# Second attention stage of a fused vision tower: result scaling and two norms on ScalarE, adds of whole pairs on VectorE

### What is the reference?

```python
# end of the first mixture: sel are the two chosen experts' results
combined = jnp.einsum('bskd,bsk->bsd', sel, conf)
h = h + layer_norm(x + combined, out_g, out_b)
# second attention, on _layernorm(h)
embs = jax.nn.relu(x @ We1 + be1) @ We2 + be2
kq = jax.nn.relu(x @ Wk1 + bk1) @ Wk2 + bk2
A = jax.nn.softmax(Q @ K.T)
h = h + A @ embs
# second mixture, on _layernorm(h)
logits = x @ router_w + router_b
top_w, sel = jax.lax.top_k(logits, 2)
top_w = jax.nn.softmax(top_w)
```

### What was edited?

The combination of the expert results is split: ScalarE scales the results in place by the confidences (eight activations), and VectorE adds them with two adds of a whole pair. The two norms ahead of the transposes are written by ScalarE as `rs * x + off`, with `off = -mean * rs` made by one small VectorE operation. The confidences are written straight into their table, without a copy. All step times and the period are new, and waits are added where a buffer now has another reader or writer.

```diff
-PERIOD = 22
+PERIOD = 32.6
 ATTENTION_STEPS = (
-    (-72, ("fetch",)), (2, ("shift",)), (11, ("combine",)), (69, ("norm", 0, 0)), (80, ("residual", 0)), (91, ("residual", 1)),
-    (105, ("norm", 1, 0)), (123.5, ("norm", 1, 1)), (144.3, ("turn", 0)), (148, ("att_in", 0)), (149.3, ("att_in", 1)),
-    (152.8, ("att_in", 2)), (153, ("att_in", 3)), (161.5, ("att_kq",)), (164.4, ("att_v",)), (169.7, ("att_max", 0)),
-    (176.4, ("att_max", 1)), (184.6, ("att_out", 0)), (193.4, ("att_out", 1)), (209.2, ("norm", 2, 0)), (212, ("norm", 2, 1)),
-    (219.5, ("turn", 1)), (223.2, ("route", 0)), (233, ("route", 1)), (233.1, ("send",)))
+    (-20.7, ("fetch",)), (123.3, ("shift",)), (151.4, ("combine",)), (170.0, ("norm", 0, 0)), (238.2, ("residual", 0)),
+    (238.3, ("residual", 1)), (248.9, ("norm", 1, 0)), (260.3, ("norm", 1, 1)), (282.3, ("turn", 0)),
+    (291.9, ("att_in", 0)), (309.2, ("att_in", 1)), (310.7, ("att_in", 2)), (310.8, ("att_in", 3)), (315.8, ("att_kq",)),
+    (324.4, ("att_v",)), (333.4, ("att_max", 0)), (343.3, ("att_max", 1)), (347.7, ("att_out", 0)),
+    (369.2, ("att_out", 1)), (376.4, ("norm", 2, 0)), (389.8, ("norm", 2, 1)), (407.6, ("turn", 1)),
+    (408.6, ("route", 0)), (421.3, ("route", 1)), (424.9, ("send",)))
...
-            dve.tensor_scalar(p.conf[:, :, 0], p.gap_t[:, :], -0.5, 0.5, ALU.mult, ALU.add).then_inc(p.conf_done, 1)
-            dve.tensor_scalar(p.conf[:, :, 1], p.gap_t[:, :], 0.5, 0.5, ALU.mult, ALU.add).then_inc(p.conf_done, 1)
-            dve.wait_ge(p.conf_done, 2 * t + 2)
-            dve.tensor_copy(conf_all[:, bass.ts(pair, 8)], p.conf[:, :, :].rearrange("p c k -> p (c k)"))
+            conf = conf_all[:, bass.ts(pair, 8)].rearrange("p (c k) -> p c k", k=2)
+            dve.tensor_scalar(conf[:, :, 0], p.gap_t[:, :], -0.5, 0.5, ALU.mult, ALU.add)
+            dve.tensor_scalar(conf[:, :, 1], p.gap_t[:, :], 0.5, 0.5, ALU.mult, ALU.add)
...
 # TensorE, turn
                         pe.wait_ge(x_done[n], 4 * (p + 1))
+                        if n == 0 and p >= WAYS:
+                            pe.wait_ge(x_kept[1], p - WAYS + 1)
...
 # ScalarE
+                    def combine(p):
+                        a = slots[p % WAYS]
+                        act.wait_ge(loaded[p % WAYS], 64 * (p // WAYS + 1))
+                        for e in range(2):
+                            for c in range(4):
+                                at = 8 * p + 2 * c + e
+                                part = act.activation(a.back[:, e, c, :], a.back[:, e, c, :], ACT.Identity,
+                                                      scale=conf_all[:, at:at + 1])
+                            part.then_inc(shared_out, 1)
+
+                    def norm(p, n, part):
+                        a = slots[p % WAYS]
+                        if part == 0:
+                            return
+                        act.wait_ge(offset[n - 1], p + 1)
+                        if n == 1 and p >= WAYS:
+                            act.wait_ge(x_turn[0], p - WAYS + 1)
+                        if n == 2 and p >= WAYS:
+                            act.wait_ge(sent[p % WAYS], 128 * (p // WAYS))
+                        for c in range(4):
+                            keep((a.q_row, a.z_row)[n - 1][:, c, 0:D], (a.h1, a.h2)[n - 1][:, c, :], x_done[n - 1],
+                                 bias=a.off[n - 1][:, c:c + 1], scale=a.rs[n][:, c:c + 1])
...
 # VectorE, combine
-                        dve.wait_ge(loaded[p % WAYS], 64 * (p // WAYS + 1))
                         for e in range(2):
-                            for c in range(4):
-                                if e:
-                                    dve.wait_ge(joined, 8 * p + c + 1)
-                                at = 8 * p + 2 * c + e
-                                dve.scalar_tensor_tensor(out=a.sc[:, c, :], in0=a.back[:, e, c, :], scalar=conf_all[:, at:at + 1],
-                                                         in1=(a.s, a.sc)[e][:, c, :], op0=ALU.mult, op1=ALU.add)\
-                                    .then_inc(joined, 1)
+                            dve.wait_ge(shared_out, 2 * p + e + 1)
+                            if e:
+                                dve.wait_ge(joined, 2 * p + 1)
+                            dve.tensor_tensor(a.sc[:, :, :], (a.s, a.sc)[e][:, :, :], a.back[:, e, :, :], ALU.add)\
+                                .then_inc(joined, 1)
...
 # VectorE, norm, part 1
-                        for c in range(4):
-                            dve.tensor_scalar((a.q_row, a.z_row)[n - 1][:, c, 0:D], src[:, c, :], a.mv[n][:, c, 0:1], a.rs[n][:, c:c + 1],
-                                              ALU.subtract, ALU.mult).then_inc(x_done[n - 1], 1)
+                        dve.scalar_tensor_tensor(out=a.off[n - 1][:, :], in0=a.mv[n][:, :, 0], scalar=-1.0, in1=a.rs[n][:, :],
+                                                 op0=ALU.mult, op1=ALU.mult).then_inc(offset[n - 1], 1)
...
```

More of the change, by code:

```diff
@@ L194, in picker_buffers @@
     p.i8f, p.gap, p.gap_t = sb("i8f", [C, 4, 2]), sb("gap", [C, 4]), sb("gap_t", [C, 4])
-    p.conf = sb("conf", [C, 4, 2])
     p.hot, p.place = sb("hot", [C, 4, 2, EXPERTS]), sb("place", [C, 4, 2, EXPERTS])
@@ L204, in picker_semaphores @@
     first = [sem(n) for n in ("lg_mm", "lg_kept", "top_done", "gap_done", "idx_done", "idx_f")]
-    middle = [sem(n) for n in ("gap_tanh", "conf_done", "hot_done", "both_done", "counted", "rank_mm")]
+    middle = [sem(n) for n in ("gap_tanh", "hot_done", "both_done", "counted", "rank_mm")]
     last = [sem(n) for n in ("rank_done", "placed", "summed", "slot_done", "carried")]
@@ L208, in picker_semaphores @@
         p.lg_mm, p.lg_kept, p.top_done, p.gap_done, p.idx_done, p.idx_f = first
-        p.gap_tanh, p.conf_done, p.hot_done, p.both_done, p.counted, p.rank_mm = middle
+        p.gap_tanh, p.hot_done, p.both_done, p.counted, p.rank_mm = middle
         p.rank_done, p.placed, p.summed, p.slot_done, p.carried = last
@@ L1470, in make_slot @@
                 a.rec = sbb(f"rec{k}", [C, 4])
+                a.off = [sbb(f"off{k}_{n}", [C, 4]) for n in range(2)]
                 a.xt, a.yt = sbb(f"xt{k}", [D, N]), sbb(f"yt{k}", [D, N])
@@ L1482, in tower @@
             loaded, kept_rows, sent = ([sem(f"{n}{k}") for k in range(WAYS)] for n in ("loaded", "kept_rows", "sent"))
+            shared_out, offset = sem("shared_out"), [sem(f"offset{k}") for k in range(2)]
             joined, hb_done, h1b_done, scaled, h1_done, h2_done = (
@@ L1510, in fetch @@
                             sp.wait_ge(hb_done, p - WAYS + 1)
-                            sp.wait_ge(joined, 8 * (p - WAYS + 1))
+                            sp.wait_ge(joined, 2 * (p - WAYS + 1))
                         sp.dma_start(a.s[:, :, :].rearrange("p c d -> p (c d)"), x1_rows[rows_of(p), :]).then_inc(loaded[k], 16)
@@ L1618, in _, with keep @@
                 def _(act):
-                    def keep(dst, src, done, bias=0.0, func=ACT.Identity):
-                        act.activation(dst, src, func, bias=bias).then_inc(done, 1)
+                    def keep(dst, src, done, bias=0.0, func=ACT.Identity, scale=1.0):
+                        act.activation(dst, src, func, bias=bias, scale=scale).then_inc(done, 1)
+                    def combine(p):
[19 more added lines that the diff above has]
+                                 bias=a.off[n - 1][:, c:c + 1], scale=a.rs[n][:, c:c + 1])
                     def turn(p, n):
@@ L1655, in route @@
                             pick_tanh(act, pickers[p % WAYS], p)
-                    walk(order, {"turn": turn, "att_in": att_in, "att_kq": att_kq, "att_v": att_v, "att_out": att_out,
-                                 "route": route})
+                    walk(order, {"combine": combine, "norm": norm, "turn": turn, "att_in": att_in, "att_kq": att_kq,
+                                 "att_v": att_v, "att_out": att_out, "route": route})
                 @block.vector
@@ L1683, in norm @@
                         if part == 0:
-                            done, at = ((joined, 8 * p + 4), (h1_done, 4 * p), (h2_done, 4 * p))[n]
+                            if n == 0:
+                                dve.wait_ge(joined, 2 * p + 2)
                             for c in range(4):
-                                dve.wait_ge(done, at + c + 1)
+                                if n:
+                                    dve.wait_ge((h1_done, h2_done)[n - 1], 4 * p + c + 1)
                                 dve.bn_stats(a.bn6[n][:, c, :], src[:, c, :]).then_inc(bn[n], 1)
@@ L1713, in residual @@
                             dve.wait_ge(h1b_done, p - WAYS + 1)
+                            dve.wait_ge(x_done[0], 4 * (p - WAYS + 1))
                         for c in range(4):
@@ L1747, in att_out @@
                             dve.wait_ge(kept_rows[p % WAYS], 16 * (p // WAYS))
+                            dve.wait_ge(x_done[1], 4 * (p - WAYS + 1))
                         for c in range(4):
```

(1 more changed line is left out.)

### Where does the old version spend its time?

The page is one execution under the profiler, slowest core; times in us unless marked ns, Lnnn a source line. Parts: engine busy times, 40 slices in busy tenths (PEclk is TensorE's granted clock), DMA queues, the critical chain, the costliest instruction groups (busy, mean ns, idle before and its releaser), DMA issues. The chain is left out here.

```text
span 5622.4 us, 80653 instructions
## 1 busy us (share of the span) xinstructions
PE 4603.0 (82%) x29712; PEld 3109.0 (55%) x29712; DVE 3124.7 (56%) x8850; ACT 1592.9 (28%) x3262; POOL 1868.9 (33%) x1952
## 2 busy tenths in 40 slices
PE   4788988889898888988889898877779958786891
PEld 2455555555555455555555555554469946665781
DVE  2455545545555555555555554544334479996776
ACT  1222322223222222222223222221135522222440
POOL 1123222222222222222222322221145548777671
PEclk8778889777787878789797777876689979888995
DMA  7033140422404032240422304010035532211566
GB/s 179 8 83 78 22 89 7 89 52 48 90 7 89 11 85 56 44 89 7 89 38 61 85 13 89 7 23 7 5 123 169 167 107 80 71 45 42 180 199 212
DMA packets 248093, 413.74 MB, mean 74 GB/s; under 512 B 39852, under 2 KB 147262, under 8 KB 247678
## 3 DMA queue, kind: packets, MB, share of 16 engines
q1 hardware_dynamic: 193054, 337.64, 24.6%
q0 software_dynamic: 39168, 56.80, 3.2%
q10 hardware_dynamic: 15456, 13.76, 0.7%
HBM read 216.74 MB, written 191.24 MB: 73 GB/s over the span
## 5 line engine op out<-in xcount | busy, mean ns | idle before, releaser
L805 ACT ACTIVATE shared<-ps 99x396 f32<-99x396 f32 (+1 forms) x1472 | 664.9, 499 | 1275.5 <-PE ps L646 623.6
L1099 POOL TENSOR_TENSOR rs<-eps,neg_half 99x4 f32<-99x4 f32 (+1 forms) x224 | 374.8, 1673 | 1707.9 <-DVE eps L902 1707.8
L1256 POOL DMA_INDIRECT done_rows<-m_o,m_to_row x456 | 443.2, 972 | 288.5 <-DVE m_o L1425 167.1
L962 DVE TENSOR_REDUCE mp<-ps 99x4 f32<-99x788 f32 x512 | 472.3, 971 | 99.7 <-PE ps L646 97.9
L1313 PEld LDWEIGHTS ps<-m_wt,m_g 128*128 128x128 f32 x2736 | 370.5, 191 | 45.4 <-DVE m_g L1417 9.7
L1313 PE MATMUL ps<-m_wt,m_g 128*128 128x128 f32 x2736 | 378.4, 275 | 0.8 <-DVE m_g L1417 0.8
L1117 POOL TENSOR_TENSOR two_rs<-two_eps,neg_half 99x8 f32<-99x8 f32 x32 | 52.4, 1638 | 959.4 <-DVE two_eps L1069 959.4
L689 PE MATMUL ps<-shared,vp 98*32 98x198 f32 (+1 forms) x4096 | 345.5, 421 | 6.6 <-ACT shared L805 6.6
L335 POOL DMA_INDIRECT slot_rows<-xn_row,slot x256 | 255.5, 998 | 187.1 <-DVE slot L329 115.4
L646 PE MATMUL ps<-qst,kst 64*99 64x198 f32 x2048 | 290.7, 342 | 31.5 <-ACT shared L805 18.0
L646 PE MATMUL ps<-kst,qst 64*99 64x198 f32 x2048 | 240.8, 357 | 81.0 <-DVE mp L962 55.1
(11 more groups left out here) (271 smaller groups left out, 9372.0 us busy)
## 6 DMA issues: line engine op xcount, KB each, us to landing
slot_rows<-blank SPq DMA_DIRECT2D x240, 412.5 KB
img<-x_dram SPq DMA_DIRECT2D x192, 196.0 KB
img<-x_dram SPq DMA_DIRECT2D x192, 189.0 KB
m_wt<-WM_dram SPq DMA_DIRECT2D x57, 578.0 KB
m_xrow<-slot_rows SPq DMA_DIRECT2D x114, 264.0 KB, 3.8
m_wt<-WM_dram SPq DMA_DIRECT2D x57, 450.0 KB
b_back<-done_rows SPq DMA_DIRECT2D x64, 198.0 KB
c_back<-done_rows SPq DMA_DIRECT2D x64, 198.0 KB
```

The source lines that it names most:

```text
L805: act.activation(dst, src, func, bias=bias, scale=scale).then_inc(done, 1)
L962: dve.tensor_reduce(m, ps[0:C, at:at + 2, 0:2 * TP].rearrange("p n (h t) -> p n h t", h=2)[:, :, :, 0:T], AX.X, ALU.max, negate=True).then ...
L1099: pool.tensor_tensor(lane.rs[:, 0:4 * groups], lane.eps[:, 0:4 * groups], neg_half[:, 0:4 * groups], ALU.pow).then_inc(lane.rsqrt, 1)
L1256: pool.indirect_dma_start(done_rows, bass.IndirectOffsetOnAxis(ap=to_row[:, j, c:c + 1], axis=0), o[:, j % OUT_RING, c, :], None)\
```

### What were the times without the change?

| | |
|---|---|
| median of 3 runs | 5625.8 us (5624.64 to 5649.55) |
| profiled execution: time, span | 5624.18 us, 5622.4 us |
| busy over the whole span | PE 82%, VectorE 56%, ScalarE 28%, GpSimd 33% |
| second attention, first to last work | about 4535 to 5195 us |
| weights times embeddings (L1566), first to last of 32 pairs | 4572.6 to 5145.1 us |
| VectorE add of 99x396 (L1038) | 462 ns |
| ScalarE, 128x396 with Relu; 99x4 tanh | 591 ns; 206 ns |
| GpSimd in 4700 to 4900 us: wide adds L1794, L1779 | 1343 ns, 1258 ns |
| in the drain (5110 to 5123 us): scatter with its gap, power, copy L312 | 1.29, 1.04, 0.17 us |

### Faster or slower?

Change in run time: -1.2%.

The kernel with the change takes 5575.11 us (median of 18 runs; 5534.12 to 5608.21); the kernel before, run beside it, 5647.6 us (18 runs; 5611.53 to 5686.72). The ratio is 0.9881, with a 95% interval of 0.9854 to 0.9907. The profiled execution took 5553.23 us.

A forecast was written before the change was run, and what follows sets the result against it. The prediction took VectorE as the second attention's limit before the change and GpSimd after it. (19.2 - 17) x 27 = 59 us would leave the end, giving 5567 us, range 5538 to 5608.

The forecast's parts named there:

- VectorE set the pace before: Second layer's attention: VectorE 97% busy, TensorE 83%, ScalarE 29%; a pair takes 19.5 us, about 19.2 over the stage.
- VectorE would fall from its 19 us to 13 to 14.5 us a pair: Second attention: VectorE loses 7.2 us of operations per pair and gains 1.6 us; some waiting may move to a neighbour.
- GpSimd would be the next wall: Second attention: after the change GpSimd limits the pairs, taken at 17 us each, between 18.6 and 16.5 undisturbed.
- GpSimd's undisturbed work: Scatters at 1.29 us and powers at 1.04, as in the drain, would give GpSimd 16.5 us a pair.
- the 18.6 us measured before: GpSimd's time per pair in the second attention: scatters 11.5 us, powers 3.5, wide adds 2.6, counts 1.0.
- TensorE's 16 us a pair would shrink as its clock recovered: Second attention: TensorE, 83% busy, needs 16 us a pair, and less as its clock recovers.
- 59 us would leave the end: Second attention: 19.2 - 17 us over 27 or so pairs at steady pace; the drain gives nothing.
- ScalarE's 16 activations would cost 5 to 6 us: Second attention: activations at 0.3 to 0.35 us each add 5 to 6 us to ScalarE's 6 a pair, no limit.
- The way to the other side: ScalarE's combine and norms between evictions leave TensorE and four slots waiting: pair 20.5 us, end 5661 us; chance of slower 0.07.

### Why was the prediction right, and which steps of it missed?

The change makes the kernel 1.2% faster (ratio 0.9881, 0.9854 to 0.9907) because, in the second attention, work left VectorE, which had set the pace, until GpSimd set it instead, and because the step times were moved along with the work. The stage went from 663.8 to 602.4 us in the profiled runs. Neither part alone does it: with the new times alone the kernel took 0.9948 of the time before (0.9912 to 0.9984) and its stage 653.4 us; with the moved work alone, in the old order, the ratio was 0.9984 (0.995 to 1.0019), no measurable gain. How much of the gain is the order's by itself is open: 10 us by the stage of one profile, 9 to 50 us by the ratio, of 67 us in all.

**VectorE set the pace before: right.** It was 97% busy at first, and stays at 97% and 19.19 us a pair with the new times alone. That share holds more than a us per pair of waiting beside GpSimd: in the kernel before, the confidence copy takes 1.96 us in the first pairs, 0.17 in the drain. Taking one of GpSimd's eight scatters per pair out of the kernel before left the ratio at 0.9995 (0.9954 to 1.0035) and shortened the stage by 6.2 of 663.8 us, with the pace while pairs are combined no faster (20.12 us for 19.79), though the scatters would have summed to 1.29 x 32 = 41 us.

**VectorE would fall from its 19 us to 13 to 14.5 us a pair: a little too far.** It was 84% busy in 200 us of steady pace, and 84% of 17.56 us is 14.7 us. The adds of a whole pair were taken at 0.6 us each and took 0.69 and 0.71; the two operations of four columns were taken at 0.2 us and took 0.643, since the waiting beside GpSimd falls on them now. Before it fell on the confidence copy (1.96 us) for the first pairs and on multiply-adds and small operations later; each direct write of the confidences takes 0.18 us. The forecast had named that waiting without pricing it there.

**GpSimd would be the next wall, the engine that sets the pace: right, at 17.56 us a pair for the forecast 17.** After the change it is 98% occupied with the gaps of its scatters, and its powers wait at most 0.3 us in 200 for VectorE's variances, for 12.5 before. Without one of its eight scatters a pair takes 16.56 in place of 17.56 us, and the stage 575.3 in place of 602.4.

How the forecast came to 17 us was not sound. It gave GpSimd's undisturbed work as 16.5 us a pair, but its own terms make 17.0 (eight scatters at 1.29 us, three powers at 1.04, wide adds 2.6, counts 1.0). And it expected the 18.6 us measured before to shrink because VectorE would be lighter. A scatter with its gap did go from 1.44 us ((90.0 + 28.1)/82) to 1.28 us ((89.2 + 24.9)/89), but with the new times alone, VectorE still 97% busy, it was 1.27 us ((84.9 + 22.9)/85) already. With the moved work alone it was 1.33 us. So the new order shortens the scatters by itself, whether VectorE is lighter or not; what in the order does it was not tested.

**TensorE's 16 us a pair would shrink as its clock recovered: right.** It took 15.8 us a pair at a granted clock of 0.86 before and 14.9 us at 0.93 after. With the new times alone the clock was 0.93 too and a pair took 19.19 us, so a higher clock alone does not make the pairs faster.

**59 us would leave the end: right in size, with two misses that cancel.** It multiplied 19.2 - 17 = 2.2 us by 27 pairs. The difference per pair is 19.79 - 17.56 = 2.2 us, both ends about 0.6 us higher than forecast. The 19.79 us are themselves a mean: the first nine pairs came at 18.8 us, the next twelve at 20.5, when VectorE also lost more time beside GpSimd; the forecast knew only the mean. But the steady pace holds for 21 pairs before and 23 after, not 27; the time between the first and the last cast falls by 46.5 us. The other 14.9 us come from the fill, the time until the first pair is ready to be scattered, of which the forecast had nothing: 88.5 us before, 73.6 us after. With that the stage loses 61.4 us. The fill needs both parts as well: it was 84.3 us with the new times alone and 101.0 with the moved work alone. That the forecast of 5567 us lies 8 us from the measured 5575.11 is in part luck. It was counted from 5626 us, and the kernel before, run beside the changed one, took 5647.6: the gain is 67 us by the ratio, not 59.

**ScalarE's 16 activations would cost 5 to 6 us and be no limit: right in the new order.** They occupy 5.7 us a pair and ScalarE is 62% busy. The way to the other side that the forecast named, ScalarE in its queue between the evictions holding up the others, is what happens without the new times. With the moved work in the old order VectorE, GpSimd and TensorE are busy 79, 71 and 83% and a pair takes 20.47 us. In 200 us VectorE waits 13.6 us for ScalarE's scaled results and 21.2 us for TensorE (3.8 us of the latter in the kernel before), and TensorE waits 9.7 us for an eviction of ScalarE. The forecast saw the new times as the danger; they are what avoids it. In the old order the combination stands in VectorE's queue just before the step that reads the ranks (each row's place among those of its expert). In one pair it waits 1.23 us for ScalarE, the ranks are read 3.1 us after TensorE finished them, and TensorE waits 0.97 us for ScalarE's eviction and 1.36 us for the counts that VectorE carries on. The last wait is no larger than before the change (12.0 and 11.6 us in 200); what is new are the waits for ScalarE and VectorE's waits for TensorE. Which single step out of place causes them, and whether they explain the whole lost gain, was not tested.

**How much of the relief was needed.** With the new times and the norms put back on VectorE the stage takes 614.6 us (VectorE 96% busy, 17.77 us a pair); with the combination put back instead, 604.8 us (VectorE 89%, 17.39 us a pair). In runs the two gave 0.988 (0.9818 to 0.9943) and 0.9851 (0.9785 to 0.9918), not to be told from the whole change. So VectorE was relieved of more than GpSimd let through: either half, with the new times and the direct write of the confidences, brings VectorE near or below GpSimd's pace. What the direct write is worth by itself was not tried.

In the Trainium skill, "SBUF — State Buffer", section "Who interferes with whom", a VectorE instruction with two SBUF inputs contends with a GpSimd instruction that reads SBUF, and a VectorE copy in a two-port mode contends with GpSimd too; whoever issues first holds the shared ports for the whole instruction. The changed kernel's timeline agrees for the first case:

```profile
4807.23 0.15 DVE L1721 SCALAR_TENSOR_TENSOR b_off<-b_mv,b_rs 99x4 f32<-99x4 f32 x1
4807.70 1.26 POOL L1803 TENSOR_TENSOR b_hb<-b_h,b_w_out_b 99x512 f32<-99x512 f32 x1
4807.76 1.22 DVE L1721 SCALAR_TENSOR_TENSOR b_off<-b_mv,b_rs 99x4 f32<-99x4 f32 x1 [0.38 <-POOL b_rs L1811]
4808.90 0.67 DVE L1713 BATCH_NORM_STATS2 b_bn<-b_sc 99x6 f32<-99x128 f32 x3
```

The same operation on 99x4 takes 0.15 us alone and 1.22 us when GpSimd's wide add started 0.06 us before it; the two end within 0.02 us of each other, at 4808.98 and 4808.96. Which operation is caught depends on the order in which the two engines meet: the confidence copy early in the stage before, `b_both` (1.235 us) and the multiply-adds (0.594 us) later in it, `b_off` after. So taking out the operation that showed the wait did not take out the wait.

### What carries over to other kernels?

When an engine at 97% is relieved, find the engine whose busy time plus its own issue gaps is next, and price the gain as the distance to that one (here 19.8 to 17.6 us a pair), not as the work that was taken away. That distance moves with the change: GpSimd's busy time and gaps were 18.2 us a pair before ((158.1 + 28.1)/10.25) and 17.2 us after ((170.9 + 24.9)/11.4). When work moves to another engine in a pipeline with in-order queues, move its place in the order too: the same move gave 1.2% with new times and nothing measurable with the old ones. Look at the spacing of the pairs one by one before taking a mean pace: here it hid a step from 18.8 to 20.5 us. Measure a stage by its own first and last operations, and count the fill, which was a quarter of the stage's gain.

### What did the runs show of the hardware?

A small VectorE operation can cost as much as the wide GpSimd add it meets: 0.15 us became 1.22 us on four columns, and 0.643 us in the mean of 24. The profile shows it as busy, not as idle. A scatter of 99 rows holds GpSimd for 1.00 us and leaves a gap of 0.30 us before the next, 1.29 us in all; that gap counts as idle. So GpSimd at 85% busy had no room left: with one scatter of eight left out a pair took 1.0 us less.

The part of the kernel ahead of this stage, the same code in all kernels but for the places named above, varied more than the effect: the stage began between 4509.5 us (one scatter less, changed kernel) and 4605.7 us (combination put back). In the first 2800 us the granted TensorE clock was 0.80 in the kernel before, the changed one and both kernels with one scatter less, and 0.77 to 0.78 in the others. The windows view of that stretch in the changed kernel, and in the one with the combination put back:

```profile
0.00:2800.00 2800.00, 2346.51 (x15560) 1454.48 (x15561) 1429.47 (x3286) 737.97 (x1641) 648.26 (x656) 0.80 0.28 61
```

```profile
0.00:2800.00 2800.00, 2367.50 (x15285) 1464.11 (x15289) 1410.40 (x3242) 721.32 (x1608) 637.17 (x649) 0.77 0.28 61
```

Where the mean granted clock was lower, fewer matmuls were done in the same time (15285 for 15560) with TensorE busy for longer. The 18 runs of the kernel before spread over 1.3% (5611.53 to 5686.72 us). That is why a change of 1% needs many runs; the length of the stage by itself leaves out the 96 us by which its start varied.
